# First products of 60 hidden slices in three fp32r terms instead of one fp32 product

**Profiler page.** How to read it: one execution, slowest core, us unless ns; L and a number is a source line. 1 busy time by engine, 2 the same in 40 slices (tenths; PEclk the granted TensorE clock), 3 DMA queues, 4 the chain that set the end, 5 groups by cost and what they waited for, 6 DMA issues and landing times.

```text
span 2480.5 us, 33500 instructions
## 1 busy us (share of the span) xinstructions
PE 2039.7 (82%) x10777; PEld 1573.9 (63%) x10777; DVE 1472.9 (59%) x3212; ACT 1146.3 (46%) x2653; POOL 971.3 (39%) x864
## 2 busy tenths in 40 slices
PE   3422379998998978999999997899899899979870
PEld 2312268887887856444444564788788788778760
DVE  8899858987987974777777457222222322364112
ACT  5300135453453443777777544465456465431430
POOL 2005767777776777777100004200000000027556
PEclk9655589999999976999999999999999999979995
DMA  8960162122122152678777243133244234303334
GB/s 297 342 193 1 16 174 65 48 64 61 48 64 61 37 156 66 168 184 194 194 191 182 56 114 114 54 117 114 80 123 122 72 113 123 123 5 82 119 102 118
DMA packets 296210, 282.59 MB, mean 114 GB/s; under 512 B 137552, under 2 KB 272851, under 8 KB 295311
## 3 DMA queue, kind: packets, MB, share of 16 engines
q1 hardware_dynamic: 263093, 266.16, 37.1%
q0 software_dynamic: 31744, 10.55, 2.2%
q10 hardware_dynamic: 1242, 4.25, 0.6%
HBM read 188.27 MB, written 101.43 MB: 117 GB/s over the span
## 4 chain that ended last, share of the span: by engine, by line
PE 54%; DVE 5%; POOL 3%; issue 2%; DMA 2%; ACT 2%; ACTq 0%; POOLq 0%; SPq 0%; DVEq 0%
PE bank L1329 18%; PE bank L1193 7%; PE bank L1186 7%; PE bank L1356 3%; PE bank L1315 2%; PE bank L1241 2%; PE bank L1247 2%; PE bank L1492 2%; POOL xs_d L953 2%; PE bank L1124 2%; PE bank L1502 2%; PE bank L1243 1%; POOL yg L973 1%; DVE am L2374 1%; PE bank L1111 1%
## 5 line engine op out<-in xcount | busy, mean ns | idle before, releaser
L888 POOL DMA_INDIRECT cells<-val,idx x672 | 744.5, 1108 | 421.2 <-issue 193.6
L2374 DVE SCALAR_TENSOR_TENSOR am<-row,below_s,RA 128x500 fp32r<-128x500 f32 (+1 forms) x700 | 435.7, 674 | 59.0 <-PE bank L1124 58.5
L1124 PE MATMUL bank<-V,am 128*125 128x260 f32 x2500 | 386.3, 295 | 44.3 <-DVE am L2374 43.4
L1826 ACT ACTIVATE turn<-piece 128x458 fp32r<-128x458 f16 x525 | 306.8, 587 | 215.3 <-PE bank L1329 190.6
L1329 PE MATMUL bank<-turn,Z_hi 125*128 125x458 f32 x1050 | 395.6, 377 | 5.9 <-issue 5.9
L1329 PE MATMUL bank<-turn,Z_lo 125*128 125x458 f32 x1050 | 390.5, 372 | 0.0
L1124 PEld LDWEIGHTS bank<-V,am 128*125 128x125 f32 x2500 | 331.4, 190 | 79.0 <-DVE am L2374 74.1
L1738 ACT ACTIVATE side<-row,plus_s 128x500 f16<-128x500 f32 (+1 forms) x448 | 257.9, 656 | 5.9 <-DVE am L2571 5.7
L936 POOL TENSOR_TENSOR XT_lo<-xT_s,XT_hi 128x250 fp32r<-128x250 f32 x5 | 3.6, 722 | 608.4 <-ACT xT_s L1856 608.4
L2740 DVE TENSOR_TENSOR scaled<-bank,RD 128x458 f32<-128x458 f32 x42 | 24.7, 630 | 350.0 <-PE bank L1329 350.0
L1111 PE MATMUL bank<-V,a 128*125 128x260 f32 x1250 | 203.7, 299 | 22.6 <-ACT a L1641 18.7
(11 more groups left out here) (510 smaller groups left out, 2859.5 us busy)
## 6 DMA issues: line engine op xcount, KB each, us to landing
piece<-cells_t SPq DMA_DIRECT2D x105, 572.5 KB, 3.9
cells<-VR SPq DMA_DIRECT2D x25, 896.0 KB, 16.8
cells<-zeros SPq DMA_DIRECT2D x25, 896.0 KB, 31.1
cells_t<-strip SPq DMA_DIRECT2D x50, 400.0 KB
RA<-cells SPq DMA_DIRECT2D x30, 625.0 KB
ring<-cells SPq DMA_DIRECT2D x30, 625.0 KB
cells<-val,idx POOLq DMA_INDIRECT x672
y_d<-ystage SPq DMA_DIRECT2D x38, 224.0 KB
```

Source lines behind the costliest of these rows:

```text
L888: pool.indirect_dma_start(out=cells, out_offset=bass.IndirectOffsetOnAxis(ap=at, axis=0), in_=number, in_offset=None).then_inc(done, 16)
L1124: last = mm(bank[4 + d][0:P, 0:260], am[:, k % NY, d * P:(d + 1) * P], V[:, s, m % HEADS, :], start=i == 0, stop=i == T - 1)
L1826: fn(turn32[:, t % KQ, :], piece[t // KQ][:, t % KQ, :], ACT.Copy).then_inc(t32_rdy, 1)
L2374: stt(am[:, y % NY, 0:n], row1[:, m % 3, 0:n], below_s[:, s, h:h + 1], slot_of(c, s)[:, 0:n], ALU.is_ge, ALU.mult).then_inc(am_rdy, 1)
```

**Starting point.**

| what | value |
|---|---|
| time, median of 3 runs | 2483.04 us (2480.62 to 2485.61) |
| the profiled execution's own time | 2482.35 us |
| its span in the profile | 2480.5 us |
| TensorE (PE) busy | 2039.7 us, 82% of the span |
| VectorE (DVE) busy | 1472.9 us, 59% |
| ScalarE (ACT) busy | 1146.3 us, 46% |
| mean granted TensorE clock | 0.905 |
| first products (L1186) | 448 records, 199.0 us busy, from 960.4 to 1511.7 us |

**Task.**

```python
scores = _layernorm(agg, ln_gamma, ln_beta).reshape(M, HEADS, NUM_EXPERTS).mean(1)
topk_s, topk_i = jax.lax.top_k(scores, TOP_K)      # 2 of 4 experts
w = jax.nn.softmax(topk_s, axis=-1)
out = jnp.zeros_like(x)
for ei in range(NUM_EXPERTS):
    g = jnp.where(topk_i == ei, w, 0.0).sum(-1)
    hh = jax.nn.gelu(x @ W1[ei] + b1[ei], approximate=False)   # 256 -> 512
    out = out + g[..., None] * (hh @ W2[ei] + b2[ei])          # 512 -> 256
```

**Change tried.** In units 16 to 75 the first product is made from parts: the weights W1 and the 500 rows are each split into a high part in fp32r (a copy on ScalarE) and the rest (a subtraction on VectorE), and TensorE adds high x high, low x high and high x low, each over two halves of the 256 inputs. That is 6 fp32r matmuls instead of 2 fp32 ones. ScalarE makes 4 copies for the weights and 4 for the rows of blocks 1 to 4. VectorE makes 8 subtractions, and 4 additions that put the whole weights together again, because the low parts of W1 are written in the place of the whole W1. The high parts and the rows' low parts lie in the place of the residual rows X, which are therefore loaded again from DRAM (24 tiles, 125 x 24 x 256 values) behind the steps of the attention and ahead of the loads of the 19 sums. The whole diff:

```diff
--- before.py
+++ after.py
@@ -57,6 +57,9 @@
 
 BLOCKS, SLICES, KEPT = 7, 7 * 16, 19
 RING2, NHID, NBUF = 4, 3, 6
+
+
+SPLIT, WHOLE = 16, 76
 
 PARTS = (slice(0, 8), slice(8, 20), slice(20, 25))
 
@@ -177,7 +180,9 @@
         y_d = dram("y_d", [KEPT, P, TILES * D])
 
 
-        RA = sb("RA", [128, (RA0 + 12800) // 2])
+        RA, (_, W1x_hi, xb_hi, xb_lo) = shared(
+            "RA", (RA0 + 12800) // 2,
+            [("RA_low", [128, RA0 // 2], FP32), ("W1x_hi", [128, 4, 2 * 512], F32R), ("xb_hi", [128, 2, 500], F32R), ("xb_lo", [128, 2, 500], F32R)])
         X = RA[0:P, RA0 // 2:RA0 // 2 + T * D].rearrange("p (t d) -> p t d", d=D)
         RA16 = RA[:, :].bitcast(FP16)
         slot1 = [RA16[:, 0:SLOT]] + [RA16[:, RA0 + k * SLOT:RA0 + (k + 1) * SLOT] for k in range(5)]
@@ -196,13 +201,13 @@
         Win = Wout = below(2 * D).rearrange("p (k n) -> p k n", k=2)
         Wself = below(2 * D).rearrange("p (k n) -> p k n", k=2)
 
-        VR, (V,), (_, FW, ring2, hid, ystage, V2, V2a, tab2, onehot2, onehot2f, virt2, virt2s), (_, _, ybuf_a, _, _, _, ybuf_b, _, diagt), (XT, *piece, turn32, Z_lo, Wagg, over_j, over_i, over, over_rest), (xn_all, _, FWA, W1_hi, W1_lo, b2_1, gates1_T), (_, _, yg) = shared(
+        VR, (V,), (_, FW, ring2, hid, ystage, V2, V2a, tab2, onehot2, onehot2f, virt2, virt2s), (_, W1x_lo, _, ybuf_a, _, _, _, ybuf_b, _, diagt), (XT, *piece, turn32, Z_lo, Wagg, over_j, over_i, over, over_rest), (xn_all, _, FWA, W1_hi, W1_lo, b2_1, gates1_T), (_, _, yg) = shared(
             "VR", T * 1040,
             [("V", [128, T, HEADS, 260], F32R)],
             [("XT_a", [128, 2, CC], FP32), ("FW", [128, 8192], FP32), ("ring2", [128, RING2 * SLOT], FP16), ("hid", [128, NHID, 500], FP32), ("ystage", [P, 2, 512], FP32),
              ("V2", [128, T, HEADS, 32], BF16), ("V2a", [128, T, 64], BF16), ("tab2", [P, T, 24], FP32),
              ("onehot2", [128, T, 16], BF16), ("onehot2f", [128, T, 16], FP32), ("virt2", [16, 192], BF16), ("virt2s", [16, HEADS], FP32)],
-            [("XT_b", [128, 2, CC], FP32), ("FW_b", [128, 8192], FP32), ("ybuf_a", [P, 4, TILES, D], FP32), ("gap_a", [128, RING2 * SLOT // 2 - 4 * TILES * D], FP32), ("hid_b", [128, NHID, 500], FP32), ("ystage_b", [P, 2, 512], FP32),
+            [("XT_b", [128, 2, CC], FP32), ("W1x_lo", [128, 4, 2 * 512], F32R), ("FW_b", [128, 4096], FP32), ("ybuf_a", [P, 4, TILES, D], FP32), ("gap_a", [128, RING2 * SLOT // 2 - 4 * TILES * D], FP32), ("hid_b", [128, NHID, 500], FP32), ("ystage_b", [P, 2, 512], FP32),
              ("ybuf_b", [P, 2, TILES, D], FP32), ("gap_b", [128, 952], FP32), ("diagt", [P, TILES, P], FP32)],
             [("XT", [128, 2, CC], FP32)] + [(f"piece{k}", [128, KQ, CW], FP16) for k in range(KQ)]
             + [("turn32", [128, KQ, CW], F32R), ("Z_lo", [P, T, D], F32R), ("Wagg", [128, 3, 2, D], FP32), ("over_j", [128, T, 32], F32R),
@@ -407,6 +412,8 @@
         scat = [sem(f"scat{k}") for k in range(3)]
         landed1 = sem("landed1")
         landed2 = sem("landed2")
+        part_hi = sem("part_hi")
+        part_lo = sem("part_lo")
         strip_in = [sem(f"strip_in{k}") for k in range(2)]
         strip_out = [sem(f"strip_out{k}") for k in range(2)]
 
@@ -540,6 +547,20 @@
         assert LATE[0] == ("down", 4 * KEPT + 3)
         block_of = lambda k: tiles_of(k // 16)
         sums_upto = lambda k: upto(k, lambda i: tiles_of(i // 4))
+
+        split = lambda k: SPLIT <= k < WHOLE
+
+        def parts_at(k):
+
+
+            b, e, m = k // 16, k // 4 % 4, k % 4
+            return ([("rows", b + 1)] if k % 16 == 15 and split(k + 1) else []) + ([("weights", e)] if k < 16 and m == 3 else [])
+
+        PARTED = [part for k in range(SLICES) for part in parts_at(k)]
+        part_no = lambda part: PARTED.index(part) + 1
+
+        LAST_SPLIT = [max(k for k in range(SPLIT, WHOLE) if k // 4 % 4 == e) // 4 for e in range(4)]
+        WHOLED = sorted(range(4), key=lambda e: LAST_SPLIT[e])
 
         def by_sign(s):
 
@@ -777,6 +798,8 @@
                 if g % 3 == 0 and g // 3 < 2 * T:
                     turn_cells(g // 3)
 
+            sp.wait_ge(part_lo, len(PARTED) + 4)
+            spread(X[:, 0:T - 1, :], in_x1[:, 0:T - 1, :], ld_x1)
             sp.wait_ge(pre_st, 64 * KEPT)
             sp.wait_ge(am2_rdy, 25 * CHUNKS)
             sp.wait_ge(a2_used, 25 * CHUNKS)
@@ -1182,8 +1205,22 @@
                     if k:
                         pe.wait_ge(pre_act, k)
                     n = P * block_of(k)
-                    for i in range(2):
-                        last = mm(bank[5][:, 0:n], f0w1[:, e, i, m * 128:(m + 1) * 128], XT[:, i, 500 * b:500 * b + n], start=i == 0, stop=i == 1)
+                    if split(k):
+                        if k % 16 == 0:
+                            pe.wait_ge(part_hi, part_no(("rows", b)))
+                        hi, lo = (w[:, e, :].rearrange("p (k n) -> p k n", k=2)[:, :, m * 128:(m + 1) * 128] for w in (W1x_hi, W1x_lo))
+                        if b == 1 and m == 0:
+                            pe.wait_ge(part_lo, part_no(("weights", e)))
+                        for i, (w, x) in enumerate(((hi, xb_hi), (lo, xb_hi), (hi, xb_lo))):
+                            if i == 2 and k % 16 == 0:
+                                pe.wait_ge(part_lo, part_no(("rows", b)))
+                            for j in range(2):
+                                last = mm(bank[5][:, 0:n], w[:, j, :], x[:, j, 0:n], start=i == 0 and j == 0, stop=i == 2 and j == 1)
+                    else:
+                        if WHOLE <= k < WHOLE + 16 and m == 0:
+                            pe.wait_ge(part_lo, len(PARTED) + WHOLED.index(e) + 1)
+                        for i in range(2):
+                            last = mm(bank[5][:, 0:n], f0w1[:, e, i, m * 128:(m + 1) * 128], XT[:, i, 500 * b:500 * b + n], start=i == 0, stop=i == 1)
                     last.then_inc(pre_up, 1)
                 else:
                     pe.wait_ge(pre_act, k + 1)
@@ -1699,6 +1736,11 @@
                             act.wait_ge(pre_dn, k - NHID + 1)
                         c = k // 4 % 4 * 4 + k % 4
                         n = P * block_of(k)
+                        for kind_of, at in parts_at(k):
+                            if kind_of == "rows":
+                                fn(xb_hi[:, :, :], XT[:, :, 500 * at:500 * at + 500], ACT.Copy).then_inc(part_hi, 1)
+                            else:
+                                fn(W1x_hi[:, at, :], FW[:, 1024 * at:1024 * at + 1024], ACT.Copy).then_inc(part_hi, 1)
                         fn(hid[:, k % NHID, 0:n], bank[5][:, 0:n], ACT.Gelu, bias=b1_T[:, c:c + 1]).then_inc(pre_act, 1)
 
             hidden_of(UNITS[0:FIRST])
@@ -2555,8 +2597,28 @@
                     tt(to.rearrange("p (t d) -> p t d", d=D), bank[6 + half][0:P, 0:n * D].rearrange("p (t d) -> p t d", d=D),
                        cast([P, n, D], b2_of[e], 1), ALU.add).then_inc(pre_ev, 1 if nt > 2 else 2)
 
+            def low_rows(b):
+
+                dve.wait_ge(part_hi, part_no(("rows", b)))
+                tt(xb_lo[:, :, :], XT[:, :, 500 * b:500 * b + 500], xb_hi[:, :, :].bitcast(FP32), ALU.subtract).then_inc(part_lo, 1)
+
+            def weights_of(k):
+
+
+                e = k % 4
+                if k < 4:
+                    dve.wait_ge(part_hi, part_no(("weights", e)))
+                    tt(W1x_lo[:, e, :], FW[:, 1024 * e:1024 * e + 1024], W1x_hi[:, e, :].bitcast(FP32), ALU.subtract).then_inc(part_lo, 1)
+                elif k == LAST_SPLIT[e]:
+                    tt(FW[:, 1024 * e:1024 * e + 1024], W1x_lo[:, e, :].bitcast(FP32), W1x_hi[:, e, :].bitcast(FP32), ALU.add).then_inc(part_lo, 1)
+
+            def rows_at(g):
+
+                return [k // 16 for kind, k in units_at(g) if kind == "up" and k % 16 == 0 and split(k)]
+
             for k in sums_at(-1):
                 take_sum(k)
+                weights_of(k)
             for c in range(CHUNKS):
                 n = P * tiles_of(c)
                 dve.wait_ge(ld_row[c % 2], LD_ROW[c % 2] + 16 * (c // 2 + 1))
@@ -2574,13 +2636,17 @@
                         for h in range(HEADS):
                             last = stt(am2[:, g % NY2, h, 0:n], row2[:, c % 2, h, 0:n], below_s[:, s, h:h + 1], ring2_of(c, s), ALU.is_ge, ALU.mult)
                     last.then_inc(am2_rdy, 1)
+                    for b in rows_at(g - 2) if g >= 2 else []:
+                        low_rows(b)
                     if s == 18 and c:
                         combined(c - 1)
                     for k in sums_at(g - 4) if g >= 4 else []:
                         take_sum(k)
+                        weights_of(k)
             for g in range(25 * CHUNKS - 4, 25 * CHUNKS):
                 for k in sums_at(g):
                     take_sum(k)
+                    weights_of(k)
             dve.wait_ge(am2_used, 25 * CHUNKS)
             take_sum(KEPT)
             combined(CHUNKS - 1)
@@ -2675,6 +2741,7 @@
                 step(last)
 
             take_sum(KEPT + 2)
```

(1 more changed line is left out.)

**Predicted.** The prediction took TensorE to set the pace where the change acts. Saving 24 us on 60 first products, less 3 us for side work and 1 us for the reload, took 20 us off 2483: 2463 us, range 2455 to 2474 us.

**After the run.** Faster: a run takes 0.64% less time than it did.

| | before | changed |
|---|---|---|
| median of 5 runs | 2481.30 us | 2465.75 us |
| lowest to highest | 2480.62 to 2485.61 us | 2459.53 to 2470.79 us |
| span of the profiled execution | 2480.5 us | 2457.8 us |
| from the first to the last first product | 551.2 us | 532.8 us |

The ratio is 0.9936, with a 95% interval of 0.9914 to 0.9957: faster, by 11 to 21 us. The forecast was 2463 us, with 2455 to 2474 us as the range. Single executions of the changed kernel lie up to 11 us apart, so the stage of the 112 units, taken from the traces, tells more than the spans: it is 18.4 us shorter. The profiled execution also came to that stage 3.1 us sooner (957.3 against 960.4 us), in code that the change does not touch.

What follows compares the result with a forecast made beforehand.

Steps and rivals of the forecast that it cites:

- TensorE bounds the stage: Where the change acts, TensorE is busy for all of 60 us, VectorE 46.19 and ScalarE 46.23, so TensorE savings shorten the kernel.
- A product of 1.47 us, 0.40 us less than before: First product in each of 60 units: six fp32r matmuls at 0.215 us plus one load, against 1.87 us; saves 24 us.
- One unhidden weight load of 0.19 us in front, the others hidden: In each split first product, only one weight load shows, 0.19 us in front of the six matmuls.
- The rival: Each fp32r matmul's 0.19 us load unhidden: unit takes 2.4 us, 0.53 us more, kernel 2519 us; slower was given 0.04.
- Side work that gives back 3 us: Eight ScalarE copies (10 us) and twelve VectorE subtractions or additions (15 us) mostly fit in free time, costing 3 us.
- A reload that costs up to 1 us: Reloading 3.07 MB takes 16 us, fitting between the last masks and first weighted sum; 1 us allowed.
- The sum of 20 us: Whole kernel: 24 us saved on first products minus 4 us given back, 20 us off 2483 us.

**Why the prediction was right, and what in it was not.**

The main cause of the gain is that TensorE sets the pace of the mixture's stage, and that each of 60 first products takes 0.31 us less of it: 1.87 us as four fp32 records, 1.56 us as six fp32r matmuls (medians, from the first start to the start of the next operation). That is 18.8 us; the stage from the first to the last first product went from 551.2 to 532.8 us, 18.4 us less, and the median of five runs from 2481.30 to 2465.75 us. With the old fp32 products put back, and all else of the change kept, the kernel took as long as before (ratio 0.9996, interval 0.9986 to 1.0005). That 18.8 and 18.4 lie so close is in part chance, as the fourth point below says.

- **TensorE bounds the stage: right.** It was busy for all of a stretch of 60 us before, and for 59.63 us of it after the change. VectorE and ScalarE, at three quarters, kept up.
- **A product of 1.47 us, 0.40 us less than before: too low, by 0.09 us.** This is the mis-sized term. The prediction took 0.212 us for a fp32r matmul of 458 columns from the last stage's share of the chain of waits, which was right (the trace has a median of 0.210 us there), but then put only 0.215 us for 500 columns. By the columns it is 0.212 x 500 / 458 = 0.231 us, and the measured median is 0.227 us. Six of these, and 0.2 us at the two edges of the unit, are the 1.56 us. The gain on the products was 18.8 us and not 24. A slip of the sum adds to it: six times 0.215 and 0.19 are 1.48 us, so the forecast's own terms save 0.39 us a unit, and 23 us in all.
- **One unhidden weight load of 0.19 us in front, the others hidden: right in size, by luck.** The measured 0.2 us stand half in front and half behind, and the old fp32 product pays them too (1.87 - 4 x 0.419). They are no price of the new form. The rival, in which no load is hidden and a product takes 2.4 us, falls with the measured 1.56 us.
- **Side work that gives back 3 us: about right in the traces, not seen in the times.** The eight copies took about 1.04 us each and the twelve subtractions and additions 1.2 us each, 8 and 15 us where the prediction had 10 and 15. In the trace of the changed kernel a mask came 0.95 us later ahead of the 60 units, which cost 0.8 us; between their products 1.4 us were added; and one product waited for the rows' low part and took 0.6 us longer. That is nearly 3 us. It is hidden in the 18.4 us, because TensorE's granted clock rose sooner in the traced execution: the first four units took 2.3 us less than before (a clock of 0.91 against 0.79), in work that the change leaves alone. The times bound the side work lower: with it and the old products the median was 2483.04 us, against 2484.42 us for the kernel before on the same chip, so at most 1.2 us more by the interval. Which of the two is nearer was not settled.
- **A reload that costs up to 1 us: it costs nothing that shows.** It lies between the last masks and the first weighted sum, 39.06 us apart both before and after. With the reload made twice the median was 2463.85 us, against 2464.06 us with one. In that run one reload took 17 us, as the 16 us from its size and rate had it.
- **The sum of 20 us: near, though its largest term was 5 us too high.** The two comparisons of medians show 15.6 and 20.4 us, the stage 18.4 us. With the measured terms the sum is 18.8 us less up to 3 us for the side work, 16 to 19 us. That the time came out within 3 us of the forecast also has to do with the start of the count: the forecast counts from 2483 us, the comparison from 2481.30 us.

The gain does not go on in this way. With a third of the six matmuls left out as well, the 60 products took 26.1 us less than in the changed kernel, but the stage only 16.5 us and the kernel 13.2 us (2450.87 us). Of the 9.6 us between, 2.8 us came from a lower granted clock ahead of the 60 units, in code that both kernels share. In the stretch of the 60 units TensorE's waits for VectorE to take sums out of PSUM grew from 2.2 to 7.3 us, and the 1.7 us that are left are about what one more fall of the clock to half costs.

**What to carry to other kernels.**

In a stage where one engine is busy from end to end and the others at three quarters, price a change on that engine alone, by start-to-start times of the same kind of instruction, scaled by its size; extra work on the others comes nearly free as long as the queue in front of the bound engine doesn't run dry. Check how much of that slack is left before cutting further: here the first 18.3 us on the products gave 16.9 us in their stretch, and the next 26 gave 19. Before you compare two traces by their stages, compare the granted clock in them too: here it was worth up to 3 us, as much as the side work. A transfer that lies in a stretch in which its buffer is not needed can be doubled as a test of whether it costs anything.

**What the runs showed of the hardware.**

At a granted clock of 1.00, back-to-back fp32r matmuls have a start-to-start median of 0.227 us at 500 columns, 0.210 us at 458 and 0.173 us at 376, each with a new weight load of 0.188 us beside it, and of 0.120 us at 260 columns (line L1124 of the kernel before), with a load of 0.185 us beside it. That is 0.454 to 0.462 ns per column. The load's record is longer than the pace at 260 and 376 columns, so its length is not what the load costs in such a stream. A fp32 matmul shows as two records, of 0.419 us each at 500 columns, so 0.838 us as a whole. So a fp32 product costs 3.7 fp32r ones of the same width (0.838 / 0.227), and three fp32r terms save a fifth of it. What makes a fp32r column 9 to 11% longer than one period of 2.4 GHz (0.417 ns) wasn't tried. What is above that period grows with the columns, from 12 ns at 260 to 19 ns at 500, so it is not only a fixed price of each matmul. The Trainium skill (TensorE: Matmul & The Clock Gate, Back-to-back issue gap) gives an isolated gap of N / 2.4 + 2.5 ns at the full clock, which for 500 columns makes 211 ns, an estimate by that page. The fp32r matmuls here are slower than that by 16 ns, and the measurement decides.

Each unit also pays about 0.1 us at either edge: the gap from its first to its second matmul is 0.33 us instead of 0.227, and the one from its last to the next operation is 0.32 us. The old fp32 products pay the same 0.2 us (1.87 - 4 x 0.419).

In the kernel before, the granted clock fell to its lower level (1.2 GHz) once among the 60 units, and a second product of eight fp32 records (256 columns each) took 3.53 us there instead of 1.92 us. TensorE had waited 0.99 us for ScalarE just ahead of it.
